# Constant fill by DMA instead of memset in the feed-forward, and attention copies moved from ScalarE to VectorE

### What does this kernel compute?

```python
x = _layernorm(x + _L0_attn_ref(x, Wq, Wk, Wv, Wo))
x = _layernorm(x + _L0_ffn_ref(x, gate_w, gate_scale, up_w, up_scale, down_w, down_scale))

def _dequant(wq, scale):
    return (wq.astype(jnp.float32) - 128.0) * scale[:, None]
# feed-forward: H = 2048, I = 8192
h = jax.nn.silu(x @ Wg.T) * (x @ Wu.T)
out = h @ Wd.T
```

### What does the change do?

In attention the copy of the transposed probabilities (`c_pTe`) and the scaling of the diagonal (`c_D`) move from ScalarE to VectorE. In the feed-forward the memsets are gone; GpSimd first copies a constant of -128 (1 MB in bf16) from HBM into the buffer, waits for it, and then issues the two accumulating transfers. GpSimd itself waits for the matmuls of iteration i-2.

```diff
+    negc = nc.dram_tensor("negc", [128, 4096], BF16, kind="ExternalInput")
...
-                        t.wait_ge(ss, c_D[m])
+                        t.wait_ge(vv, c_D[m])
                         if m >= 1:
-                            t.wait_ge(ss, c_pTe[m - 1])
+                            t.wait_ge(vv, c_pTe[m - 1])
...
                         c_ae[m] = inc(v.tensor_copy(abv(attn_o + 1024 * mh + 128 * mqt, 128),
                                                     pvs[m % 2][:, :]), "vv")
+                    if 0 <= n - 1 < NIT:
+                        m = n - 1
+                        v.wait_ge(tm, c_tD[m])
+                        c_pTe[m] = inc(v.tensor_copy(abv(pT_o + 640 * (m % 2), 640), pTp[:, :]), "vv")
...
-                    if 0 <= n - 1 < NIT:
-                        m = n - 1
-                        s.wait_ge(tm, c_tD[m])
-                        c_pTe[m] = inc(s.copy(abv(pT_o + 640 * (m % 2), 640), pTp[:, :]), "ss")
...
-                    @block.scalar
-                    def _(s, n=n):
-                        s.wait_ge(vv, c_rec[n])
-                        c_D[n] = inc(s.mul(Dm_sb[:, 128 * (n % 2):128 * (n % 2) + 128], d01_sb[:, :],
-                                           sums_sb[:, 2 * (n % 2) + 1:2 * (n % 2) + 2]), "ss")
+                        v.wait_ge(vv, c_rec[n])
+                        c_D[n] = inc(v.scalar_tensor_tensor(
+                            Dm_sb[:, 128 * (n % 2):128 * (n % 2) + 128], d01_sb[:, :],
+                            sums_sb[:, 2 * (n % 2) + 1:2 * (n % 2) + 2], d01_sb[:, :],
+                            ALU.mult, ALU.mult), "vv")
...
-                    @block.vector
-                    def _(v, i=i):
-                        if i >= 2:
-                            v.wait_ge(tm, c_u[i - 2])
-                        c_ms[i] = inc(v.memset(abv(wgu_o + 4096 * (i % 2), 4096), -128.0), "vv")
-
                     @block.gpsimd
                     def _(g, i=i, ii=ii):
-                        g.wait_ge(vv, c_ms[i])
+                        if i >= 2:
+                            g.wait_ge(tm, c_u[i - 2])
                         pn = "we" if i % 2 == 0 else "wo"
+                        cload = inc(g.dma_start(abv(wgu_o + 4096 * (i % 2), 4096), negc[:, :]), pn, 16)
+                        g.wait_ge(sems[pn], cload)
                         inc(g.dma_start(abv(wgu_o + 4096 * (i % 2), 2048),
                                         wg_is[ii, :, :], accum_op=ALU.add), pn, 16)
```

More of the change, by code:

```diff
@@ L293, in _ @@
                         m = n - 2
-                        t.wait_ge(ss, c_pTe[m])
+                        t.wait_ge(vv, c_pTe[m])
                         if m >= 2:
@@ L638, in build_nc @@
                 for o in range(OC):
[L639 to L643, removed]
                     @block.gpsimd
                     def _(g, o=o, half=half):
-                        g.wait_ge(vv, c_wms[o])
+                        if o >= 2:
+                            g.wait_ge(tm, d_mm[o - 2])
                         pn = "we" if o % 2 == 0 else "wo"
+                        cload = inc(g.dma_start(abv(wd_o + 4096 * (o % 2), 4096), negc[:, :]), pn, 16)
+                        g.wait_ge(sems[pn], cload)
                         inc(g.dma_start(abv(wd_o + 4096 * (o % 2), 2048),
@@ L735, in _prep_shared @@
     ones_r = np.ones((1, 128), np.float32)
-    return dict(wq_os=wq_os, wk_os=wk_os, wv_ks=wv_ks, wo_os=wo_os,
+    negc = np.full((128, 4096), -128.0, dtype=ml_dtypes.bfloat16)
+    return dict(negc=negc, wq_os=wq_os, wk_os=wk_os, wv_ks=wv_ks, wo_os=wo_os,
                 wg_is=wg_is, wu_is=wu_is, wd_os=wd_os, scales=scales,
```

### What does the profiler show before the change?

One profiled execution on the slowest core, in us unless ns is written; L12 is line 12 of the kernel. 1 busy time (PEld: TensorE's weight loads), 2 busy tenths in 40 slices (PEclk: granted clock), 3 DMA queues, 4 the chain that ended last, 5 costly groups with the idle time before them and its releaser, 6 DMA issues.

```text
span 4608.0 us, 24120 instructions; the slowest of 8 cores (4592.7 to 4608.0 us)
## 1 busy us (share of the span) xinstructions
PE 2273.4 (49%) x9360; PEld 968.5 (21%) x9360; DVE 775.0 (17%) x836; ACT 974.5 (21%) x1211; POOL 194.0 (4%) x249
## 2 busy tenths in 40 slices
PE   2963344584445445454454544545445445454453
PEld 1432222330112112121121221212212112122110
DVE  0112222213211111111111111111111111111113
ACT  0039999525111111111000000111111111000033
POOL 0000000000000000000000000000000000000000
PEclk9975555696667667677676777766767767667676
DMA  7310000120222222222222222222222222222301
GB/s 147 65 38 1 1 1 1 29 45 0 28 37 28 30 34 28 36 29 28 37 28 31 33 28 37 28 33 31 28 37 28 28 36 28 34 30 28 37 9 73
DMA packets 36384, 147.67 MB, mean 32 GB/s; under 512 B 4273, under 2 KB 6450, under 8 KB 35634
## 3 DMA queue, kind: packets, MB, share of 16 engines
q0 software_dynamic: 35408, 127.94, 20.8%
q1 hardware_dynamic: 866, 18.20, 1.1%
HBM read 265.66 MB, written 8.39 MB: 59 GB/s over the span
## 4 chain that ended last, share of the span: by engine, by line
PE 43%; DMA 22%; ACT 11%; DVE 10%; issue 10%; another core or an unknown queue 2%; POOL 1%; DVEq 0%; ACTq 0%; POOLq 0%; SPq 0%
DMA ab<-wu_is 14%; PE psG L580 13%; PE psD L663 12%; PE psU L588 10%; DMA ab<-wd_os 7%; DVE ab L559 5%; ACT L331 3%; PE psQ L189 2%; DVE ab L643 2%; PE psW L391 2%; ACT ab L331 2%; ACT L349 1%; PE psS L425 1%; ACT L437 1%
## 5 line engine op out<-in xcount | busy, mean ns | idle before, releaser
L580 PE MATMUL psG<-ab 128*128 128x512 bf16 x2048 | 609.7, 471 | 1149.4 <-DMA ab<-wu_is 1149.4
L663 PE MATMUL psD<-ab 128*128 128x512 bf16 x2048 | 531.3, 428 | 552.8 <-DMA ab<-wd_os 552.8
L601 ACT ACT_TABLE_LOAD x128 | 164.2, 1283 | 2464.5 <-PE psG L580 2464.5
L580 PEld LDWEIGHTS psG<-ab 128*128 128x128 bf16 x2048 | 233.2, 116 | 1526.9 <-issue 1389.6
L588 PE MATMUL psU<-ab 128*128 128x512 bf16 x2048 | 452.5, 379 | 0.0
L663 PEld LDWEIGHTS psD<-ab 128*128 128x128 bf16 x2048 | 218.3, 108 | 865.8 <-issue 679.7
L613 DVE SCALAR_TENSOR_TENSOR ab<-psU,scl_sb,sq_sb 128x512 bf16<-128x512 f32 x128 | 90.2, 746 | 1818.5 <-PE psU L588 1818.5
L287 PE MATMUL pT<-Dm_sb,ab 128*128 128x128 bf16 x640 | 88.6, 303 | 347.0 <-ACT Dm_sb L349 347.0
L588 PEld LDWEIGHTS psU<-ab 128*128 128x128 bf16 x2048 | 200.6, 98 | 241.5
L437 ACT ACT_TABLE_LOAD x64 | 82.1, 1283 | 747.3 <-DVE S_sb L673 548.2
L559 DVE MEMSET ab<- 128x4096 bf16 x64 | 222.2, 3472 | 52.3 <-issue 50.5
(11 more groups left out here) (66 smaller groups left out, 1423.8 us busy)
## 6 DMA issues: line engine op xcount, KB each, us to landing
ab<-wg_is POOLq DMA_DIRECT2D x64, 512.0 KB, 7.3
ab<-wu_is POOLq DMA_DIRECT2D x64, 512.0 KB, 10.4
ab<-wd_os POOLq DMA_DIRECT2D x64, 512.0 KB, 8.1
ab<-wq_os POOLq DMA_DIRECT2D x16, 512.0 KB, 5.2
ab<-wo_os POOLq DMA_DIRECT2D x16, 512.0 KB, 5.2
ab<-x_all POOLq DMA_DIRECT2D x1, 6144.0 KB, 68.4
ab<-wv_ks POOLq DMA_DIRECT2D x16, 128.0 KB, 70.5
ab<-wk_os POOLq DMA_DIRECT2D x4, 512.0 KB, 5.7
```

Source lines behind the costliest of these rows:

```text
L580: last = t.matmul(psG[i % 2][:, 512 * tt:512 * tt + 512], abv(wgu_o + 4096 * (i % 2) + 128 * k, 128), abv(y1_o + 1024 * k + 512 * tt, 512) ...
L601: s.activation(sq_sb[:, 512 * tt:512 * tt + 512], psG[i % 2][:, 512 * tt:512 * tt + 512], AF.Silu, bias=0.0, scale=scl_sb[:, ii:ii + 1]), ...
L663: last = t.matmul(psD[o % 2][:, 512 * tt:512 * tt + 512], abv(wd_o + 4096 * (o % 2) + 128 * i, 128), abv(h_o + 1024 * i + 512 * tt, 512), ...
```

### How long did it take before?

| what | value |
|---|---|
| median of 3 runs | 4633.21 us (4609.71 to 4673.23) |
| profiled execution, time / span | 4609.56 / 4608.0 us |
| busy: TensorE / ScalarE / VectorE / GpSimd | 2273.4 / 974.5 / 775.0 / 194.0 us |
| one gate/up iteration, between two starts of its matmuls (2028.76 and 2062.93) | 34.2 us |
| one down iteration: matmuls 2605.74 to 2622.15, next memset 2624.34 | 64 matmuls in 16.41 us |
| one attention item, between two starts of L287 (602.21 and 606.62) | 4.41 us |
| memset L559 / L643, mean | 3472 ns, x64 / x32 |
| VectorE mask add L313 (128x640), mean | 832 ns |
| ScalarE table loads L331, L349 (one each per item), mean | 1283 ns |
| chain that ended last, by engine | PE 43%, DMA 22%, ACT 11%, DVE 10%, issue 10% |

### What was expected?

Loading bounds the feed-forward stages, which hold most of the span; ScalarE bounds attention. The terms summed as 4633 - 1620 - 140 = 2873 us, stated as 2880 us, between 2720 and 3080, with chance 0.98 of faster.

### Faster or slower?

The kernel now needs 35.8% less time.

The kernel after took 0.642 of the time of the kernel before (95% interval 0.638 to 0.645), faster: 2961 to 2995 us against 4609 to 4673 us before. In a part of the runs the cores of one die ran at a lower granted clock and took up to 4% longer (with them the median of ten runs after is 3005.23 us), and the ratios and kernel times given here, those of the experiments too, leave such runs out.

What follows compares the result with a forecast made beforehand.

Steps and rivals of the forecast that it cites:

- The slower case: Feed-forward: transfers of all cores may slow each other, giving 20 us an iteration and 3130 us in all; no separate chance given.
- The load chain: Feed-forward: constant about 5.5 us, then two accumulating transfers 11.4 us to first matmul; with handover 17.5 us.
- the pair rule: Feed-forward: two iterations take one load chain and one computation, 17.5 + 16.6 = 34.1 us, so one takes 17.1 us.
- ten matmuls are at half clock: Feed-forward before the change: of an iteration's 16.6 us of TensorE work, the first ten matmuls run at half clock.
- The price of the constant: Feed-forward load chain: 1.05 MB at 359 GB/s is 3 us, plus about 2.5 us issue and landing, about 5.5 us.
- Feed-forward gain: Feed-forward stages: loading overlaps computing, an iteration takes 17.3 us, gain 96 x 16.9 = 1,620 us.
- 34.2 us, 96 times: Feed-forward before the change: iteration period, 17.7 us of idle TensorE against 16.6 us of work, taken for all 96 iterations.
- Attention gain: Attention, bound by ScalarE at 4.41 us an item: the new item takes 3.3 us, gain 128 x 1.1 = 140 us.
- both table loads of an item go: Attention on ScalarE: two table loads of 1.28 us in each item both go, since only the exponential stays.
- The chain that was forecast: Attention on VectorE: 1.58 us, output copy 0.29, moved copy about 0.83, reciprocal and diagonal about 0.6 with handovers: 3.3 us.
- The way to no gain: Feed-forward: constant and accumulating transfers collide, chain about 51 us, period 34 us, time near 4,500 us; no separate chance given.

### Why was the prediction right, and where its terms were off?

**The main cause.** The change made the two weight buffers of the feed-forward overlap. Before, the memset of the next buffer stood in VectorE's program behind the gating of the current iteration, which waits for that iteration's last matmul, so a load could start only when TensorE had run out of work: 34.2 us an iteration, of which 16.6 us were matmuls. After, GpSimd waits only for the matmuls of two iterations back, and a pair of iterations takes one load chain (18.0 us) and one computation (15.5 us), 33.5 us together. Three runs show that it is the order and not the way of filling. With the change's fill by DMA kept, but waiting for the previous iteration, the kernel took 1.004 of the time of before. With the memset kept on VectorE and only moved ahead of the gating, it took 0.645, and 0.6265 with both memsets first at each stage start: better than the whole change (0.642), although attention was left as it was, and than the feed-forward half of the change alone (0.662). The attention half alone took 0.981.

**The sum.** The prediction summed 2873 us (stated as 2880, range 2720 to 3080); 0.642 of the time before is 2974 us. It was right in direction, in range and in the mechanism of the feed-forward, which is 34 of the 36 per cent, and about 100 us too optimistic. In attention it followed a loop that is not the longest. Two terms make up nearly all of the 100 us. The slower case that it named, 20 us an iteration and 3130 us, lay outside its own range; no such slowing appeared.

**The load chain and the pair rule held.** The prediction took 17.5 us for constant and weights, 34.1 us for a pair of iterations, and 17.3 us for one with some contention. Measured are 17.8 us (last matmul to next first, where each load waits for the previous iteration) and 33.5 us for a pair. The computation that follows a gap got shorter than forecast, 15.5 us instead of 16.6 us, as its first 32 matmuls took 8.75 us instead of 9.56 us. (The forecast says that ten matmuls are at half clock before; in the trace twelve follow each other at 0.38 to 0.43 us and the rest at 0.22 us. The sum used the measured 9.56 us, so nothing hangs on it.) The price of the constant, a 3 us transfer at the hardware queue's rate plus 2.5 us, was an estimate of 5.5 us; with nothing beside it 5.1 us pass from its issue to its landing and 0.5 us more until GpSimd issues the weights (2045.95 to 2051.60 in the kernel whose loads wait for the previous iteration), 5.65 us together. No row stood behind the 2.5 us, so that the sum came so close is in part luck. The Trainium skill, page "DMA: Bandwidth & Descriptors", section "Anatomy of one DMA", has a fit of 2.0 us plus bytes over 436 GB/s for transfers that GpSimd issues, which gives an estimate of 4.4 us for 1.05 MB; the measurement of 5.1 us lies above it and decides.

**Feed-forward gain mis-sized by 45 us (1620 forecast).** From the first gate matmul to the last down matmul the kernel before took 3248 us (core 1, 1175.6 to 4423.9) and the kernel after, on core 3, 1673 us (1078.3 to 2751.4): 1575 us. (Core for core it is 1546 to 1574 us on cores 0 to 3, so 45 us is the least of it.) The step that was off is "34.2 us, 96 times": that is the period inside a gate/up stage and an upper bound, since 3248/96 is 33.8 us. This is 35 us of the 45. The other 10 are what is left of two errors that go against each other. Between two stages nothing covers the load, three times 19.1 to 19.7 us of idle TensorE or 58 us in all, which the forecast didn't count. Inside its stages an iteration took 16.8 us (a gate/up iteration of the first stage 540.4/32 = 16.9 us) instead of the forecast 17.3 us, which gives back 46 us. The waits between stages come from the program, which lets every engine wait for the others behind each stage: the first constant of the down projection is issued only after the last gating (L610, which ends at 1620.29), though it goes into a buffer that the gate/up stage doesn't use (core 3):

```profile
1621.04 0.56 POOL L641 DMA_DIRECT2D ab<-negc  x1 [28.67 <-DVE ab L610]
```

No run here moves that load ahead of the end of the stage; if it could be covered whole, the 58 us are what it would bring as an estimate.

**Attention gain mis-sized by 47 us (140 forecast, 93 measured).** The forecast said that both table loads of an item go, as only the exponential stays on ScalarE, and gave 3.3 us for an item. Measured are 3.68 us. One load goes, with the scaling of the diagonal; the one ahead of the exponential stays, in all 128 items, though no other function stands between two exponentials. The page after, core 7, and the timeline of two VectorE instructions there:

```profile
L336 ACT ACT_TABLE_LOAD x128 | 164.2, 1283 | 510.3 <-DVE sc L314 502.9
```

```profile
602.75 0.81 DVE L325 CAST ab<-pT 128x640 bf16<-128x640 f32 x1
...
604.03 0.17 DVE L344 RECIPROCAL sums_sb<-sums_sb 128x1 f32<-128x1 f32 x1 [0.46 <-ACT ab L336]
```

The chain that was forecast, which ends in the copy L325, is real, but after it VectorE still waits 0.46 us for the exponential. Without that wait an item would take 3.68 - 0.46 = 3.22 us as an estimate, close to the forecast 3.3. The slower loop is the other one: mask add 0.84, table load 1.28, exponential 0.80, reciprocal 0.17, diagonal 0.27 until the next mask add begins, and 0.3 of handovers, 3.68 us. It is a loop because VectorE does everything in order: the mask add of the next item stood behind this item's reciprocal before, when ScalarE's own work of 4.41 us hid it, and now stands behind the diagonal too. The forecast followed one loop through VectorE and didn't check the second. The Trainium skill, page "ScalarE: Activation LUTs", section "What ACT_TABLE_LOAD costs", gives 1283 ns for a table load, as the rows here do; but where the page counts one for every switch to a different set, these rows have one ahead of every exponential with no other function in between, and the rows decide. Why it is there no run shows.

**The way to no gain that was named** (constant and accumulating transfers colliding until the chain takes 51 us) is refuted: with the constant the chain took 18.0 us beside the other buffer's work and 17.8 us alone. With the constant left out the kernel took 2641 us, and TensorE was busy in all of a stretch of 200 us at a DMA share of 0.62: inside a stage the waiting that is left goes with the constant.

### What carries over to other kernels?

Two buffers overlap only if, on every engine that takes part in filling them, the instruction that starts the refill stands ahead of the one that waits for the current computation; look in the timeline for whether a load starts before or after the last matmul, and first try moving the instruction, which here was worth more than moving the work (0.6265 against 0.662 of the time, both with attention as before) and took no extra traffic. At the start of a stage fill both buffers before anything that waits for the first result: here that was 89 us. The moved memset together with the attention half was not run. When work moves to an in-order engine, write down every loop through it, each engine's part included, and take the longest; and count table loads from the rows, one for each activation if the rows say so.

### What did the runs show of the hardware that was not expected?

- After shorter gaps TensorE's next matmuls were mostly faster, but the length of the gap alone does not tell by how much. At full clock (2.4 GHz) 32 of them take 7.07 us. Before, the 32 gate matmuls that begin an iteration took 9.56 us after 17.7 us of idleness. In the kernel after (core 3) they took 8.7 to 9.9 us, once 7.07 us, after gaps of 3.2 to 5.3 us, and only 8.4 to 8.7 us after the four gaps of 19 to 38 us ahead of stages. In the kernel with both memsets first (core 1) they took 7.07 us after 28 of 42 gaps of up to 2.5 us, and 8.6 to 8.8 us after the other 14.
- After a gap of 4 us the clock fell only when the matmuls had begun again. Before, after 17.7 us of idleness, the first twelve matmuls (from 2028.76) followed each other at 0.38 to 0.43 us, half clock. In the kernel after (core 3), when they began again at 2022.35 after 4.05 us of idleness, the first five followed each other at 0.215 us (full clock), the next eight at 0.38 to 0.43 us (half clock), and the rest at 0.22 us again. In the stretch from 1300 to 1500 us the granted clock was 0.70 before, 0.96 after (core 3), and 1.00 without the constant.
- A table load of 1.28 us stands ahead of each of the 128 exponentials, even with no other function on ScalarE in between.
- 101 MB more through the software queue on each core, 229 instead of 128 MB, hardly lengthened the weight transfers: to landing the second transfer of a gate/up iteration took 10.2 us after and 10.4 us before, those of the down projection 8.5 and 8.1 us.
